# Product scratch divided by head group in a two-layer transformer kernel on eight cores

**Profiler page.** The page is one execution under the profiler, slowest core; times in us unless marked ns, Lnnn a source line. Parts: engine busy times, 40 slices in busy tenths (PEclk is TensorE's granted clock), DMA queues, the critical chain, the costliest instruction groups (busy, mean ns, idle before and its releaser), DMA issues.

```text
span 382.1 us, 7560 instructions; the slowest of 8 cores (373.7 to 382.1 us)
## 1 busy us (share of the span) xinstructions
PE 331.6 (87%) x2899; PEld 142.0 (37%) x2899; DVE 263.8 (69%) x493; ACT 239.3 (63%) x349; POOL 109.7 (29%) x291
## 2 busy tenths in 40 slices
PE   0489799999999997998889888898989889899994
PEld 0264244433433332364444433333433323233352
DVE  3775656777888788868986889978431999960042
ACT  1350057786668996578767651796982578689810
POOL 2698123433312133221352320421120420120020
PEclk9999899999999998999999999999999999999999
DMA  7358660000000000000035040000022000000000
GB/s 151 131 182 192 171 118 2 3 2 2 0 2 2 0 3 3 0 2 0 2 124 127 10 117 2 0 2 2 0 61 68 0 3 2 1 2 2 2 14 14
DMA packets 18867, 14.45 MB, mean 38 GB/s; under 512 B 4624, under 2 KB 18576, under 8 KB 18704
## 3 DMA queue, kind: packets, MB, share of 16 engines
q1 hardware_dynamic: 18256, 13.44, 13.2%
q10 hardware_dynamic: 576, 0.54, 1.1%
HBM read 8.20 MB, written 5.77 MB: 37 GB/s over the span
## 4 chain that ended last, share of the span: by engine, by line
PE 48%; DVE 23%; ACT 12%; issue 8%; DMA 6%; POOL 1%; SPq 1%; POOLq 0%; DVEq 0%; ACTq 0%
DVE l_negp L672 14%; PE ps L821 12%; ACT l_pT L640 6%; PE ps L795 6%; PE ps L759 6%; PE ps L775 6%; PE ps L1279 3%; PE ps L779 3%; DMA x_tm<-in_x 3%; DMA Ks<-scr_k 3%; DVE m_work L902 2%; PE ps L1293 2%; PE ps L1298 2%; ACT Qs L660 2%; PE ps L835 1%
## 5 line engine op out<-in xcount | busy, mean ns | idle before, releaser
L672 DVE TENSOR_REDUCE l_negp<-ps 128x2 f32<-128x1024 f32 (+3 forms) x144 | 163.6, 1162 | 35.3 <-PE ps L779 21.8
L640 ACT ACTIVATE l_pT<-ps 128x1024 f32<-128x1024 f32 (+2 forms) x144 | 135.8, 976 | 33.1 <-PE ps L795 32.5
L821 PE MATMUL ps<-l_pT,vs 128*32 128x256 f32 (+2 forms) x1152 | 86.4, 380 | 1.2 <-ACT l_outT L647 0.7
L775 PE MATMUL ps<-Ks,Qs 64*128 64x512 bf16 (+3 forms) x352 | 57.3, 338 | 7.6 <-DMA Ks<-scr_k 2.6
L795 PE MATMUL ps<-Qs,Ks 64*128 64x256 bf16 (+3 forms) x544 | 54.5, 275 | 7.8 <-DVE l_negp L672 3.5
L759 PE MATMUL ps<-ident_bf 128*128 128x512 bf16 x203 | 55.0, 386 | 2.8 <-ACT l_pT L640 1.3
L660 ACT ACTIVATE Qs<-ps 3x512 bf16<-3x512 bf16 (+1 forms) x48 | 31.5, 656 | 30.5 <-PE ps L835 29.7
L896 POOL TENSOR_TENSOR n_rs<-n_ve,neg_half 128x2 f32<-128x2 f32 (+1 forms) x20 | 15.8, 789 | 95.0 <-DVE n_ve L890 94.9
L602 POOL CAST l_mparts<-l_negm 128x4 bf16<-128x4 f32 (+1 forms) x48 | 9.6, 236 | 103.1 <-DVE l_negm L677 77.5
L623 POOL TENSOR_SCALAR_AFFINE_SELECT l_pT<-l_pT 128x512 f32<-128x512 f32 x32 | 20.2, 636 | 59.9 <-ACT l_pT L640 59.9
L821 PEld LDWEIGHTS ps<-l_pT,vs 128*32 128x32 f32 x1152 | 23.9, 108 | 36.0 <-issue 21.2
(11 more groups left out here) (131 smaller groups left out, 364.9 us busy)
## 6 DMA issues: line engine op xcount, KB each, us to landing
Ks<-scr_k SPq DMA_DIRECT2D x6, 288.0 KB, 7.0
w_sb<-in_w_pack SPq DMA_DIRECT2D x1, 1600.0 KB, 13.3
Qs<-scr_q SPq DMA_DIRECT2D x4, 288.0 KB, 5.9
scr_q<-l_pT SPq DMA_DIRECT2D x2, 384.0 KB, 3.7
scr_k<-l_pT SPq DMA_DIRECT2D x2, 384.0 KB, 6.0
Ks<-scr_k SPq DMA_DIRECT2D x6, 96.0 KB, 3.1
Ks<-scr_k SPq DMA_DIRECT2D x4, 144.0 KB, 2.8
x_tm<-in_x SPq DMA_DIRECT2D x4, 128.0 KB, 6.6
```

Source lines behind the costliest of these rows:

```text
L640: act.activation(dst, src, ACT.Exp, scale=SCALE).then_inc(exped, 1)
L672: dve.tensor_reduce(dst, src, AX_X, ALU.max, negate=True).then_inc(reduced, 1)
L775: last = pe.matmul(outs[par], Qs[s.layer][r:r + ROWS, s.g * PAIRS + h2, qs:qs + P], Ks[s.layer][r:r + ROWS, s.g * PAIRS + h2, x.at:x.at + ...
L821: last = pe.matmul(pv_ps[VCOLS * h:VCOLS * (h + 1), a:a + wide], vs[s.layer][:, x.kt, s.g * GH + h, :], pT[m % PRING][:, h, a:a + wide], s ...
```

**Starting point.**

| what | value |
|---|---|
| median of three runs | 383.08 us |
| the profiled execution's own time, as the span of its slowest core | 382.1 us |
| TensorE, VectorE, ScalarE, GpSimd busy | 87%, 69%, 63%, 29% |
| VectorE busy, 60 to 70 us | 6.80 of 10 us |
| chunks 2 and 3 of x: first statistics on VectorE | 10.66 us, 12.30 us |
| first activation of ScalarE, after the small inputs | 11.65 us |
| last product writes of chunk pair 0 issued | 24.96 to 26.52 us |
| first matmul of the maxima | 35.13 us |
| one load of a quarter, issue on SyncE | 0.43 to 0.51 us |
| split 3 on GpSimd, start | 74.74 us |
| matmuls that weigh the masked block begun at 77.61 us | 79.38 us |
| weights of the later stages, 1600 KB | issued at 2.83 us |

**Task.**

```python
# x: (4, 1024, 128) float32; H = 16 heads of HD = 8
def layer0(x):
    xn = ln(x) * g_attn + b_attn
    q, k, v = split(xn @ qkv_w + qkv_b)               # 16 heads of 8
    a = softmax(causal(q @ k.T / sqrt(8))) @ v
    a = a @ out_w + out_b
    y = x + a; xs, vs = ln1(y), 0
    for _ in range(8):
        u = tanh(a @ w_ctx + xs @ w_x + b_inl)
        vs = vs + 0.1 * (u - xs - vs); xs = xs + 0.1 * vs
    y = y + xs
    return y + gelu(ln2(y) @ ff_w1 + ff_b1) @ ff_w2 + ff_b2

x = ln(x + layer0(x))
x = ln(x + x @ weight.T + pooled(x) @ disha)
x = ln(x + softmax(q1 @ k1.T / sqrt(8)) @ v1 @ Wout + bout)   # full attention
x = ln(x + relu(x @ W1 + b1) @ W2 + b2)
```

**Change tried.** The scratch of each layer is divided into one tensor for head group 0 and one for groups 1 to 3. So that a head group stands on neighbouring partitions, the columns of the q and k weights are copied on chip into that order (`wg`), on ScalarE for layer 0 and on GpSimd for layer 1, and the biases are loaded in it (`cg_sb`). Each part has its own writes and its own `written` semaphore. In layer 0 SyncE's order becomes write, load, write, load for part 0 and part 1 of chunk pair 0, then of pair 1. The first stage goes through chunks 0 and 1 in turn, then 2 and 3. The large weight load is issued ahead of the last load of layer 0, the small inputs ahead of ScalarE's first k step. The clearing of `vs` moves to GpSimd's start, GpSimd's preparations move from ahead of the first maximum to ahead of split 3, and VectorE's fill of `Ks` of layer 1 moves to split 2.

```diff
@@ -74,14 +74,17 @@
 
-def write_products(sp, to, parts, side, done):
-
+def write_products(sp, to, parts, side, part, done):
+
+    g0, g1 = LOAD_GROUPS[part]
+    p0, p1 = g0 * GH * HD, g1 * GH * HD
     first = 0
...
         rows = to[first * HD:(first + count) * HD, :, :].rearrange("(j d) h t -> (d h) j t", d=HD)
-        of = parts[:, n, :].unsqueeze(1).to_broadcast([P, count, parts.shape[-1]]) if side == 0 else parts[:, 0:count, :]
+        of = (parts[p0:p1, n, :].unsqueeze(1).to_broadcast([p1 - p0, count, parts.shape[-1]]) if side == 0
+              else parts[p0:p1, 0:count, :])
         sp.dma_start(rows, of).then_inc(done, 16)
@@ -260,9 +263,12 @@
     def __init__(self, u):
-        out = [(0.5 * b + i, ("first", name, b)) for b in range(len(FIRST_CHUNKS)) for i, name in enumerate(FIRST_STEPS)]
-        out += [(6.2, ("load", 0, 0, 0)), (6.3, ("load", 0, 0, 1)), (7.8, ("load", 0, 1, 0)), (7.9, ("load", 0, 1, 1)),
-                (8.5, ("warm", 0, 0, WARM_LOAD))]
+        out = [((b // 2) * 3.1 + 0.5 * (b % 2) + i, ("first", name, b))
+               for b in range(len(FIRST_CHUNKS)) for i, name in enumerate(FIRST_STEPS)]
+        for n in range(len(LOAD_CHUNKS[0])):
+            for part in range(len(LOAD_GROUPS)):
+                out += [(10 + 2 * n + part, ("first", "write", (n, part))), (10.5 + 2 * n + part, ("load", 0, n, part))]
+        out += [(20, ("warm", 0, 0, WARM_LOAD))]
         self.u = u
@@ -563,7 +569,7 @@
 
-            sp.wait_ge(handed.written[layer][n], WRITES)
+            sp.wait_ge(handed.written[layer][n][part], WRITES)
             for side in range(2):
@@ -571,11 +577,11 @@
                         t0, t1 = t0 // SHARE, t1 // SHARE
-                heads = scr[layer][side][:, :, t0 * P:t1 * P].rearrange("r (h two) t -> two r h t", two=2)
+                heads = scr[layer][side][part][:, :, t0 * P:t1 * P].rearrange("r (h two) t -> two r h t", two=2)
                 for par in range(2):
...
                     sp.dma_start(slots[side][layer][r:r + PRODUCT_ROWS, g0 * PAIRS:g1 * PAIRS, t0 * P:t1 * P],
-                                 heads[par][:, g0 * PAIRS:g1 * PAIRS, :]).then_inc(loaded[layer][n][part], 16)
+                                 heads[par]).then_inc(loaded[layer][n][part], 16)
 
@@ -631,7 +637,8 @@
                 for n in range(len(LOAD_CHUNKS[0])):
-                    act.wait_ge(handed.written[0][n], WRITES)
+                    for part in range(len(LOAD_GROUPS)):
+                        act.wait_ge(handed.written[0][n][part], WRITES)
             act.wait_ge(keyed, entry[1] + 1)
...
@@ -954,12 +961,13 @@
     def sync(sp, name, b):
-        n = load_of[b]
-        if name in ("k", "v") and b + 1 == LOAD_CHUNKS[0][n][1]:
-            s = "kv".index(name)
-            t0, t1 = chunks[LOAD_CHUNKS[0][n][0]][0], sum(chunks[b])
-            sp.wait_ge(s_parted[s], b + 1)
-            write_products(sp, scr[s][:, :, t0 * P:t1 * P], load_parts[n][:, s, :, :], s, written[n])
+        if name == "write":
+            n, part = b
+            c0, c1 = LOAD_CHUNKS[0][n]
+            t0, t1 = chunks[c0][0], sum(chunks[c1 - 1])
+            for s in range(2):
+                sp.wait_ge(s_parted[s], c1)
+                write_products(sp, scr[s][part][:, :, t0 * P:t1 * P], load_parts[n][:, s, :, :], s, part, written[n][part])
 
@@ -968,7 +976,7 @@
             if b == 0:
-                act.wait_ge(small_in, 48)
+                act.wait_ge(small_in[0], 48)
             act.wait_ge(n_turned, b + 1)
@@ -1000,7 +1008,7 @@
             if b == 0:
-                dve.wait_ge(small_in, 48)
+                dve.wait_ge(small_in[0], 48)
             left(0)
@@ -1009,6 +1017,7 @@
             if b == 0:
+                dve.wait_ge(small_in[1], 64)
                 dve.wait_ge(v_clear, 4)
@@ -1024,6 +1033,7 @@
                     pe.wait_ge(w_first_in, 16)
+                    pe.wait_ge(grouped, 4)
                 pe.wait_ge(x_ready, b + 1)
...
@@ -1091,7 +1101,9 @@
             sp.wait_ge(s_parted[s], b + 1)
-            write_products(sp, scr[s][:, :, t0 * P:(t0 + nt) * P], parts[s][b][:, :, :], s, written[b])
+            for part in range(len(LOAD_GROUPS)):
+                write_products(sp, scr[s][part][:, :, t0 * P:(t0 + nt) * P], parts[s][b][:, :, :], s, part,
+                               written[b][part])
 
...
@@ -1429,8 +1443,9 @@
 def two_layer_kernel(nc, x, w_pack, c_pack, r_pack, share, out):
-    scr = [[nc.dram_tensor(f"scr_{n}{layer}", [PRODUCT_ROWS, H, OWN if layer and n == "q" else SEQ], BF16,
-                           kind="Internal").ap() for n in "qk"] for layer in range(2)]
+    scr = [[[nc.dram_tensor(f"scr_{n}{layer}_{part}", [PRODUCT_ROWS, (g1 - g0) * GH, OWN if layer and n == "q" else SEQ],
+                            BF16, kind="Internal").ap() for part, (g0, g1) in enumerate(LOAD_GROUPS)]
+            for n in "qk"] for layer in range(2)]
     with ExitStack() as ctx:
@@ -1449,6 +1464,8 @@
         share_sb = sb("share_sb", [P, SHARE])
+        wg = {n: sb(f"wg_{n}", [P, D]) for n in ("q0", "k0", "q1", "k1")}
+        cg_sb = sb("cg_sb", [P, 2, 2])
         slots = [[sb(f"{side}s{layer}", [P, H // 2, OWN if layer and side == "Q" else SEQ], BF16)
@@ -1460,11 +1477,31 @@
         def W(n):
+            if n in wg:
+                return wg[n][:, :]
             at, width = W_AT[n]
...
         def C(n):
+            if n[1:] in wg:
+                return cg_sb[:, int(n[2]), "qk".index(n[1]):"qk".index(n[1]) + 1]
             return c_sb[:, C_AT[n]:C_AT[n] + 1]
+
+        def copy_by_group(copy, n, done):
+
+            at, _ = W_AT[n]
+            by_dim = w_sb[:, at:at + D].rearrange("p (d h) -> p d h", d=HD)
+            for g0, g1 in LOAD_GROUPS:
+                to = wg[n][:, g0 * GH * HD:g1 * GH * HD].rearrange("p (d h) -> p d h", d=HD)
+                copy(to, by_dim[:, :, g0 * GH:g1 * GH]).then_inc(done, 1)
+
+        def load_biases(queue, layer, done):
+
+            first = C_AT[f"bq{layer}"]
+            for g0, g1 in LOAD_GROUPS:
+                by_dim = c_pack[:, first:first + 2].rearrange("(d h) c -> d h c", d=HD)
+                queue.dma_start(cg_sb[g0 * GH * HD:g1 * GH * HD, layer, :], by_dim[:, g0 * GH:g1 * GH, :])\
+                    .then_inc(done, 16)
 
@@ -1477,16 +1514,18 @@
 
-        w_first_in, w_in, small_in, blank, cut_out, id_ready, lin_added, half_set = (sem(n) for n in (
-            "w_first_in w_in small_in blank cut_out id_ready lin_added half_set").split())
+        w_first_in, w_in, c_in, small_in, blank, cut_out, id_ready, lin_added, half_set = (sem(n) for n in (
+            "w_first_in w_in c_in small_in blank cut_out id_ready lin_added half_set").split())
         v_clear = [sem(f"v_clear{layer}") for layer in range(2)]
+        grouped = [sem(f"grouped{layer}") for layer in range(2)]
         x_in = [sem(f"x_in{b}") for b in range(len(FIRST_CHUNKS))]
...
             [sem(f"rows_set{layer}") for layer in range(2)], w_in,
-            [[sem(f"written{layer}_{n}") for n in range(len(c))] for layer, c in enumerate(LOAD_CHUNKS)],
+            [[[sem(f"written{layer}_{n}_{part}") for part in range(len(LOAD_GROUPS))] for n in range(len(c))]
+             for layer, c in enumerate(LOAD_CHUNKS)],
             [sem(f"v_made{layer}") for layer in range(2)], [sem("own_made")])
...
@@ -1519,8 +1558,9 @@
                         .then_inc(x_in[b], 16)
-                sp.dma_start(w_sb[:, W_FIRST:], w_pack[:, W_FIRST:]).then_inc(w_in, 16)
                 for entry in program.order:
+                    if entry == ("load", 0, 1, 1):
+                        sp.dma_start(w_sb[:, W_FIRST:], w_pack[:, W_FIRST:]).then_inc(w_in, 16)
                     if entry[0] in stages:
@@ -1528,11 +1568,18 @@
             def _(act):
+                act.dma_start(c_sb[:, :], c_pack).then_inc(c_in, 16)
                 act.dma_start(w_sb[:, 0:W_FIRST], w_pack[:, 0:W_FIRST]).then_inc(w_first_in, 16)
-                act.dma_start(c_sb[:, :], c_pack).then_inc(small_in, 16)
-                act.dma_start(r_sb[:, :, :], r_pack.unsqueeze(0).to_broadcast([P, len(R_AT), D])).then_inc(small_in, 16)
-                act.dma_start(share_sb[:, :], share).then_inc(small_in, 16)
+                load_biases(act, 0, c_in)
+                act.wait_ge(w_first_in, 16)
+                for n in ("q0", "k0"):
+                    copy_by_group(lambda to, of: act.activation(to, of, ACT.Copy), n, grouped[0])
                 for entry in program.order:
+                    if entry == ("first", "k", 0):
+                        act.dma_start(r_sb[:, :, :], r_pack.unsqueeze(0).to_broadcast([P, len(R_AT), D]))\
+                            .then_inc(small_in, 16)
+                        act.dma_start(share_sb[:, :], share).then_inc(small_in, 16)
+                        load_biases(act, 1, small_in)
                     if entry[0] in stages:
@@ -1550,18 +1597,20 @@
                 pool.wait_ge(half_set, 1)
+                clear_values(pool, 0)
```

(17 more changed lines are left out.)

**Effect.** Slower: a run takes 5.1% more time than it did.

The changed kernel takes 402.76 us (median of 4 runs, 401.33 to 403.29), the kernel before 382.72 us beside it: ratio 1.0511, 95% interval 1.0478 to 1.0544. It is 20 us slower. All figures are from executions in the fast of the chip's two states; one execution of a later run, at 397.86 us with one die at a lower clock, is left out.

What follows compares the result with a forecast made beforehand. The prediction took a chain of transfers, later TensorE, as the bound: 383.1 - 4.5 + 6.4 + 1.5 = 386.5 us, forecast as 386.0 us since some stall may be caught up; range 379.5 to 390.5 us.

Steps and rivals of the forecast that it cites:

- The two costs that I named: GpSimd's preparations ahead of split 3, plus 6.4 us, and VectorE's fill in a busy stretch, plus 1.5 us.
- The gain at the start: Start of the kernel: the first key matmul moves from 51.5 to about 47 us, minus 4.5 us.
- First product writes at 18 us: First stage: product writes of the first chunk pair go out at about 18 us instead of 25 us.
- Load of groups 1 to 3 landed at 37 us: SyncE's queue: group 0 lands at about 27 us, the other groups at about 37 us instead of 42.1 us.
- my sum: SyncE's queue, per round: about 3 us issuing six writes, 3.05 us until the last lands, 2 us issuing four loads.
- The last writes of layer 0: Before the first exponential, which needs all layer 0 writes: four rounds of writes and loads end at about 47 us.
- The gain that I named: First stage: first chunks no longer queue behind 1.6 MB of weights; ScalarE no longer waits until 11.65 us for small inputs.
- GpSimd's block ahead of split 3: Split 3: preparations and weight copies delay a mask by 7.5 us, about 1.1 us of it slack; plus 6.4 us.
- VectorE's fill at split 2: The 3.47 us fill moves into a stretch where VectorE is 68% busy: plus 1.5 us, part of it hidden.
- Some of the stall caught up later: Later stages: some of the stall may be caught up, so the sum of 386.5 us became a forecast of 386.0 us.

Runs made afterwards that it cites:

- the second and the third run: Changed kernel with VectorE's fill back ahead of the first maximum: 396.3 us; changed kernel with GpSimd's block back there and the large weight load early: 398.6 us.

**Why the prediction was wrong.**

The main cause of the 20 us: work was moved out of idle time into the paths that every engine waits for, and the transfers were put in an order in which each waits for the landing of the one before. Four edits to the changed kernel bring it from 402.8 to 382.1 us, the time of the kernel before. Making GpSimd's fills wait for VectorE's last scaling alone brought 3.5 us; VectorE's fill back in its old place 6.4 us; GpSimd's block of preparations and the weight transfer back in theirs 4.1 us; both writes of a chunk pair ahead of both its loads 6.2 us. That is 20.2 us in sum, and all together brought 20.7 us. That the sum fits so well is in part luck: the second and the third run each gained 1.4 us in a later stretch where TensorE happened to be granted its full clock, and the third also lost 3.9 us at the start.

Below, a split is GpSimd's splitting of the row maxima of one sequence of attention, and splits 1 to 4 are landmarks in the order of work.

- **The direction held, the size did not.** I had forecast 386.0 us, slower; the kernel takes 402.76 us, far outside 379.5 to 390.5 us. The two costs that I named exist. The gain at the start, which was to offset them, came out as a loss.
- **The start: forecast 4.5 us sooner, measured 6.6 us later.** This is the step that failed, by 11 us. It had two parts.
  - *First product writes at 18 us: they went out at 23.6 us.* Before the change they went out at 21.6 us; the 25 us that I set against my 18 us is the time of the key writes. The prediction put nothing on GpSimd's fills holding up VectorE's scaling of a chunk. Before the change the scaling was held for one fill (3.57 us). With the clearing of `vs` moved to GpSimd's start, its fills of `Qs`, `Ks` and the pads stood back to back and held it for 8.46 us. With GpSimd made to wait until the scaling was done, it took 0.59 us and the writes went out at 15.6 us. Of these 8 us only 4.9 us reached the landing of the next load, since the loads wait for the fills.
  - *Load of groups 1 to 3 landed at 37 us: it landed at 48.3 us.* From the first write to this landing I had reckoned 19 us; it took 24.7 us. The two rounds of write and load, up to the end of the second load's issue, took 17.0 us, close to the 16.1 us of my sum. What was priced too low is the landing after it: the sum left 2.9 us, and it took 7.7 us. The rows of the kernel before had it: counted from the start of the issue of its last transfer, the same load took 9.59 us to land there, and 9.05 us in the changed kernel. The waits between the rounds cost as well: with both writes issued ahead of both loads, and nothing else altered, the load landed 4.1 us earlier and the kernel took 396.6 us instead of 402.8 us.
  - The last writes of layer 0, which I had at about 47 us, held the first exponential until 58.84 us. Its matmul had ended at 58.47 us, so this wait cost under 0.4 us.
  - The gain that I named is real but was lost behind the held scaling. ScalarE's first activation came at 8.47 us instead of 11.65 us before the change. With the large weight transfer issued early again it came at 13.23 us.
- **GpSimd's block ahead of split 3: forecast 6.4 us, measured 8.2 us.** The mechanism was right. With VectorE's fill out of the way, the stretch between splits 2 and 4 takes 29.40 us with the block, and 21.17 us in the kernel before. TensorE stands 5.66 us for the mask, and the rest goes with the clock: the next 16 weighing matmuls took 1.94 us instead of 1.07 us. I had not counted that a stop is paid twice.
- **VectorE's fill at split 2: forecast 1.5 us, measured 5.2 us.** With GpSimd's block out of the way, the stretch took 26.34 us with the fill and 21.16 us without it. I had argued from VectorE's share of 68% that part of it would hide. But the maxima pass through a few buffers in a fixed order, so TensorE stood 3.41 us at once, and then ran part of the stretch at the lower clock.
- **Some of the stall caught up later: none was.** The lag was 19.2 us at split 4 and 19.2 us at the last split, at 358 us. What moved later stretches in the other runs, by 1.3 to 1.4 us either way, went with the granted clock and not with the lag.

The block and the fill together take 12.5 us, a little less than 8.2 + 5.2.

**What to carry to other kernels.**

Before moving work, look at the length of the gaps where it goes and not at the engine's mean share. VectorE was busy 6.80 of 10 us before the change (60 to 70 us), but the idle rest was made of gaps of 0.3 to 1.5 us. Moved out of a stretch in which all wait for a transfer, a fill of 3.5 us cost 5.2 us there. In a queue that waits, issue all that is ready (here all writes) before the first thing that waits for a landing, even if a small first piece then lands a little later; here that alone was worth 6.2 us. And price a transfer by its landing in the trace, 9.59 us here, and not by its issue. Last, ask what the piece that is to land early is needed by: here the consumer was still busy with its warming matmuls until 39.2 us, so there was nothing to win by dividing.

**What the runs showed of the hardware.**

GpSimd fills that follow each other without a wait kept VectorE's float32 tensor_scalar out for all of them (8.46 us across fills of 3.51 and 3.51 us and two that take 1.84 us together; one single instruction took 8.40 us). In the kernel before, the same instruction came through after one fill (3.57 us for two), at a place where GpSimd waited for a semaphore. There, too, VectorE's scalar_tensor_tensor and tensor_tensor ran at their usual 0.48 and 0.42 us while GpSimd filled `Qs` (17.82 to 21.38 us). The Trainium skill, SBUF — State Buffer, section Who interferes with whom, has tensor_scalar among the operations that can take the port pair shared with GpSimd, with the loser blocked for the whole of the other's instruction. The trace agrees, in that tensor_scalar was held and the other two were not; the hold here went on over several GpSimd instructions (8.40 us against 3.51 us for the longest of them).

A stop of TensorE of 3.4 to 5.7 us was followed by the lower clock: 16 weighing matmuls in 1.94 us instead of 1.07 us, a granted clock of 0.67 to 0.69 over the 10 us around it.

The Trainium skill, DMA: Bandwidth & Descriptors, section Two DMAs through the same engine are not ordered, asks the issuing engine to wait on the first transfer's semaphore before it issues one that depends on it. This kernel does so, and the trace shows what such waits cost when nothing else is issued ahead of them: SyncE had issued the second round's writes at 35.15 us and its loads began at 37.31 us; in the third round these were 43.62 and 49.47 us.
